# Two transformer layers: other PSUM banks, a third weight-copy slot, single tile loads, moments mixed into a combination, and more dummy products

### What is the reference?

```python
x = x + softmax_attention(layernorm(x))    # 16 heads of 16, biases on q, k, v and out
x = x + moe0(layernorm(x))                 # 8 experts, top 2, I = 176, and a shared expert, I = 704, with a sigmoid gate
x = x + lightning_attention(layernorm(x))  # linear attention with per-head decay, as below
x = x + moe1(layernorm(x))                 # 8 experts, top 1 by sigmoid, I = 512

# moe0:      sum_k w_k * down_e(silu(gate_e(x)) * up_e(x)) + shared(x) * sigmoid(x @ sgw)
# lightning: scores = (q k^T) * decay ; o = scores v + (q * q_decay) S ; S = blk_decay * S + (k * k_decay)^T v
# moe1:      out[t] = max_prob[t] * down_e(silu(gate_e(x[t])) * up_e(x[t])), e = argmax
```

### Which lines change?

- Linear attention's first projections use other banks: keys 4 and 5 (from 2 and 3), queries 6 and 7 (from 4 and 5), values 2 and 3 (from 6 and 7), turned keys 4 and 5 (from 6 and 7).
- Copies of down weights get a third slot, in a part of `XT`. Copy i now waits for the tile three before it, not two. Gate and up copies keep two slots.
- The rows of a loaded tile of the second experts come in one DMA with a stepped source, where there were two.
- In `combine`, the moments of a tile follow its second addition at once; `aggregate` is split off and called at the end of `combine`.
- The dummies at the start become 40 (from 36), and five more follow each of the two groups of first transposes.

```diff
--- before.py
+++ after.py
@@ -135,7 +135,7 @@
 
 
 NQ = 4 * UN + LAG + 4
-WARM = 36
+WARM = 40
 BULK = 12
 TAIL_BANKS = (3, 4, 5, 0, 1, 2)
 SCORE_BANKS = 4
@@ -153,15 +153,15 @@
     for kt in range(KT):
         u.add(("xt", 2, 0, kt), 3 * kt)
     for m in range(KT):
-        u.add(("k1", 0, m), 2 + m)
+        u.add(("k1", 0, m), 4 + m)
     for m in range(KT):
-        u.add(("q1", 0, m), 4 + m)
+        u.add(("q1", 0, m), 6 + m)
     for pr in range(2):
-        u.add(("v1", 0, pr), 6 + pr)
+        u.add(("v1", 0, pr), 2 + pr)
     for kt in range(KT):
         u.add(("xt", 2, 1, kt), kt)
     for pr in range(2):
-        u.add(("kt", 0, pr), 6 + pr)
+        u.add(("kt", 0, pr), 4 + pr)
     for bank in range(SCORE_BANKS):
         u.at["sc", bank] = (bank, u.count[bank])
     for m in range(KT):
@@ -340,7 +340,8 @@
         row_of = part(R3, 0, FOUND, T * P)
         copies = {"eg": [part(W, 1024 * i, KT, I1) for i in range(2)],
                   "eu": [part(R3, 1024 * i, KT, I1) for i in range(2)],
-                  "ed": [part(R3, 2048 + 1024 * i, I1 // P, H) for i in range(2)]}
+                  "ed": [part(R3, 2048 + 1024 * i, I1 // P, H) for i in range(2)]
+                  + [XT[:, 0, :].rearrange("p (k h) -> p k h", k=I1 // P)]}
         gu0 = part(R4, 0, KT, E, GU0)
         da0 = part(R4, 5632, E, H)
         db0 = part(R4, 7680, E, H)
@@ -435,7 +436,7 @@
         in_ffn1 = sem("in_ffn1")
         in_gate1 = sem("in_gate1")
         zeroed = sems("zeroed", 2)
-        copied = {kind: sems(f"copied_{kind}", 2) for kind in ("eg", "eu", "ed")}
+        copied = {kind: sems(f"copied_{kind}", n) for kind, n in (("eg", 2), ("eu", 2), ("ed", 3))}
         consts = sem("consts")
         iotas = sem("iotas")
         vector_step = sem("vector_step")
@@ -606,10 +607,11 @@
                     h = halves_of(j)[1][1]
                     copied_expert[i] = sp.value_load(owner[1][0:1, h:h + 1], min_val=0, max_val=E - 1)
                 for kind in kinds:
-                    if i >= 2:
-                        wait_filled(sp, (kind, 1, j - 2))
-                    sp.dma_start(copies[kind][i % 2], sources[kind][:, :, bass.ds(copied_expert[i], 1), :])\
-                        .then_inc(copied[kind][i % 2], 16)
+                    n = len(copies[kind])
+                    if i >= n:
+                        wait_filled(sp, (kind, 1, j - n))
+                    sp.dma_start(copies[kind][i % n], sources[kind][:, :, bass.ds(copied_expert[i], 1), :])\
+                        .then_inc(copied[kind][i % n], 16)
 
             def expert_tiles(n, nt, k, bufs):
                 rows, out = bufs[0], bufs[5]
@@ -623,10 +625,9 @@
                         sp.dma_start(rows[:, j % ring, :], sorted_x[n][P * j:P * j + P, :])\
                             .then_inc(sorted_loaded[n][j % ring], 16)
                         return
-                    for c, (kind, h) in enumerate(halves_of(j)):
-                        first = rows_of_half(kind, h)
-                        sp.dma_start(rows[SUB * c:SUB * c + SUB, j % ring, :], sorted_x[n][first:first + SUB, :])\
-                            .then_inc(sorted_loaded[n][j % ring], 16)
+                    first, second = [rows_of_half(kind, h) // SUB for kind, h in halves_of(j)]
+                    sp.dma_start(rows[:, j % ring, :], sorted_x[n].rearrange("(n r) h -> n r h", r=SUB)
+                                 [first:second + 1:second - first]).then_inc(sorted_loaded[n][j % ring], 16)
 
                 sp.wait_ge(scattered[n], 16 * T * k)
                 if n == 1:
@@ -1058,6 +1059,9 @@
                         wait_drained(dve, keys[t % TB // 2])
                     k = step(v.bn_stats(stats[:, t, :], X[:, t, :]))
                 dve.wait_ge(vector_step, k)
+                aggregate(n, b, pr)
+
+            def aggregate(n, b, pr=None):
                 for t in norm_at(n, b, pr)[1]:
                     if t > norm_at(n, b, pr)[1][0]:
                         step(k)
@@ -1307,7 +1311,7 @@
                     v.tensor_tensor(hh[:, j % 2, 0:hw], up, sg[:, j % 2, 0:hw], ALU.mult).then_inc(drained[bank], 1)
 
                 def finish(j):
-                    dve.wait_ge(sorted_loaded[1][j % 8], 32 * (j // 8 + 1))
+                    dve.wait_ge(sorted_loaded[1][j % 8], 16 * (j // 8 + 1))
                     if j >= 4:
                         dve.wait_ge(out_sent[j % 4], 16 * (j // 4))
                     row = rows[:, j % 8, :]
@@ -1349,7 +1353,11 @@
                         dve.wait_ge(added, i)
                     v.scalar_tensor_tensor(X[:, t, :], bufs0[6][:, i, :], weight[k][:, t:t + 1], X[:, t, :],
                                            ALU.mult, ALU.add).then_inc(added, 1)
-                dve.wait_ge(added, 2 * TB * (b + 1))
+                    if k:
+                        dve.wait_ge(added, i + 1)
+                        done = step(v.bn_stats(stats[:, t, :], X[:, t, :]))
+                dve.wait_ge(vector_step, done)
+                aggregate(2, b)
 
 
             normalise_pairs(1, "o")
@@ -1367,7 +1375,6 @@
                     return
                 if c:
                     combine(0)
-                    take_moments(2, 0)
                     scale_rows(2, 0)
                 for pr in range(2):
                     bank = wait_filled(dve, ("sd", c, pr))
@@ -1392,7 +1399,7 @@
             shared_expert(1, range(EARLY, MS))
             wait_drained(dve, ("sd", 1, 1))
             combine(1)
-            normalise(2, 1)
+            scale_rows(2, 1)
 
 
             def take_v1(b, pr):
@@ -1486,7 +1493,7 @@
         def _(pe):
             t_ = nc.tensor
 
-            def transposes(n, b):
+            def transposes(n, b, dummies=0):
                 for kt in range(KT):
                     bank = wait_free(pe, ("xt", n, b, kt))
                     for t in range(TB):
@@ -1494,6 +1501,8 @@
                             pe.wait_ge(xn_done, T * n + TB * b + t + 1)
                         ins = t_.transpose(ps[:, bank, tok(t)], XN[:, TB * b + t, P * kt:P * kt + P], identity[:])
                     ins.then_inc(filled[bank], 1)
+                    if dummies:
+                        keep_warm(("qk", 0), dummies)
 
             def turn_pair(n, b, pr):
                 bank = wait_free(pe, ("xp", n, b, pr))
@@ -1546,7 +1555,7 @@
 
             pe.wait_ge(consts, 2)
             keep_warm(("xt", 0, 0, 0), WARM)
-            transposes(0, 0)
+            transposes(0, 0, 5)
             for kt in range(KT):
                 wait_drained(pe, ("xt", 0, 0, kt))
             for i in range(4):
@@ -1691,7 +1700,7 @@
                         elif c == 0:
                             out.append(w[:, :, bass.ds(expert[j], 1), :])
                         else:
-                            out.append(copies[kind][i % 2])
+                            out.append(copies[kind][i % len(copies[kind])])
                     return out
 
                 def half_products(j, kind, out, lhsT, w):
@@ -1706,13 +1715,14 @@
                     return ins
 
                 def wait_copied(kind, i):
-                    pe.wait_ge(copied[kind][i % 2], 16 * (i // 2 + 1))
+                    n = len(copies[kind])
+                    pe.wait_ge(copied[kind][i % n], 16 * (i // n + 1))
 
                 def turn_rows(i):
 
                     ring = (4, 8)[n]
                     if n == 0 or i >= FOUND:
-                        pe.wait_ge(sorted_loaded[n][i % ring], (16, 32)[n] * (i // ring + 1))
+                        pe.wait_ge(sorted_loaded[n][i % ring], 16 * (i // ring + 1))
                     bank = wait_free(pe, ("ex", n, i))
                     for kt in range(KT):
                         if n == 1 and i < FOUND:
```

### What does the profiler show before the change?

The page is one execution under the profiler, slowest core; times in us unless marked ns, Lnnn a source line. Parts: engine busy times, 40 slices in busy tenths (PEclk is TensorE's granted clock), DMA queues, the critical chain, the costliest instruction groups (busy, mean ns, idle before and its releaser), DMA issues.

```text
span 447.5 us, 6998 instructions
## 1 busy us (share of the span) xinstructions
PE 416.0 (93%) x2408; PEld 231.0 (52%) x2408; DVE 236.0 (53%) x545; ACT 166.7 (37%) x345; POOL 88.5 (20%) x101
## 2 busy tenths in 40 slices
PE   6988898999899799999999999899989998999993
PEld 5553222233422464566777756575666674354442
DVE  5399987987672247222222215787579542233331
ACT  2603766766479632103434375142202221211110
POOL 3496100000000001750000027830000051111112
PEclk9999999999999999998999999999999899999999
DMA  7249697553144820638997223263000035876530
GB/s 214 70 110 119 115 121 166 162 142 94 59 137 142 296 61 0 200 107 274 295 319 263 72 73 105 70 223 167 0 1 1 1 120 179 268 236 204 158 102 9
DMA packets 37849, 61.05 MB, mean 136 GB/s; under 512 B 5685, under 2 KB 24887, under 8 KB 37688
## 3 DMA queue, kind: packets, MB, share of 16 engines
q1 hardware_dynamic: 35080, 53.25, 42.1%
q0 software_dynamic: 2736, 7.35, 4.8%
HBM read 39.63 MB, written 15.03 MB: 122 GB/s over the span
## 4 chain that ended last, share of the span: by engine, by line
PE 68%; DVE 14%; issue 5%; DMA 5%; POOL 4%; SPq 2%; ACT 1%; POOLq 0%; DVEq 0%; ACTq 0%
PE ps L1509 28%; PE ps L1704 13%; DVE MX L1117 6%; PE ps L1624 5%; PE ps L1605 3%; POOL sorted_x L766 3%; PE ps L1570 3%; PE ps L1753 2%; DMA R<-NMT 2%; PE ps L1525 2%; PE ps L1724 2%; SPq L538 2%; PE ps L1897 2%; PE ps L1495 2%; PE ps L1920 1%
## 5 line engine op out<-in xcount | busy, mean ns | idle before, releaser
L1117 DVE TENSOR_REDUCE MX<-ps 128x1 f32<-128x512 f32 x128 | 79.6, 681 | 8.6 <-PE ps L1570 8.6
L870 ACT ACTIVATE R<-ps 128x512 f32<-128x512 f32 x128 | 66.7, 604 | 26.2 <-PE ps L1605 26.1
L1704 PE MATMUL ps<-R 128*64 (+2 forms) x364 | 63.9, 482 | 2.6 <-DMA R<-in_ffn 1.3
L766 POOL DMA_INDIRECT sorted_x<-rows_all,slot x24 | 23.6, 984 | 195.0 <-DVE slot L1255 129.8
L1307 DVE TENSOR_TENSOR R<-ps,R 128x176 f32<-128x176 f32 (+1 forms) x35 | 16.2, 462 | 77.4 <-ACT R L940 42.7
L1509 PE MATMUL ps<-R 128*128 x184 | 56.1, 430 | 0.7 <-issue 0.7
L1570 PE MATMUL ps<-R 96*128 96x512 bf16 x128 | 47.3, 382 | 4.5 <-DVE MX L1117 2.6
L1605 PE MATMUL ps<-R 99*128 99x512 bf16 x128 | 45.4, 380 | 3.9 <-DMA R<-NMT 2.2
L1704 PEld LDWEIGHTS ps<-R 128*64 128x64 f32 x364 | 27.0, 137 | 36.2 <-issue 29.3
L1509 PE MATMUL ps<-XT,R 128*128 128x512 f32 x88 | 40.5, 616 | 0.0
L1509 PEld LDWEIGHTS ps<-R 128*128 128x128 f32 x184 | 32.2, 194 | 7.6 <-issue 1.6
(11 more groups left out here) (206 smaller groups left out, 538.7 us busy)
## 6 DMA issues: line engine op xcount, KB each, us to landing
R<-in_ffn SPq DMA_DIRECT2D x26, 512.0 KB, 4.8
R<-in_ffn SPq DMA_DIRECT2D x20, 352.0 KB, 3.2
R<-in_gate SPq DMA_DIRECT2D x1, 4096.0 KB, 14.7
sorted_x<-blank SPq DMA_DIRECT2D x6, 514.0 KB, 6.0
R<-sorted_x SPq DMA_DIRECT2D x24, 128.5 KB, 2.8
R<-R SPq DMA_DIRECT2D x48, 64.0 KB, 2.6
R<-R SPq DMA_DIRECT2D x24, 128.0 KB, 6.0
sorted_x<-blank SPq DMA_DIRECT2D x12, 256.0 KB, 2.1
```

The lines of the kernel that those rows point to most:

```text
L766: g.indirect_dma_start(sorted_x[n], bass.IndirectOffsetOnAxis(ap=slot[:, k, t:t + 1], axis=0), rows_all[:, t, 0:(H, ROW)[n]], None).then_i ...
L870: s.activation(PT[:, i % NPT, :], ps[:, bank, :], ACT.Exp, scale=1.0 / HD ** 0.5)\
L1117: v.reduce_max(MX[:, u, h, qt:qt + 1], ps[:, bank, :], AX.X).then_inc(drained[bank], 1)
L1704: ins = t_.matmul(out[SUB * c:SUB * c + SUB, :], lhsT[:, P * k + SUB * c:P * k + SUB * c + SUB], ws[c][:, k], start=k == 0, stop=k == w.sh ...
```

### How fast was the old version?

| what | value |
|---|---|
| time, median of 3 runs | 447.12 us (446.03 to 448.12) |
| profiled execution, its own time | 449.23 us |
| its span in the profile | 447.5 us |
| PE (TensorE matmul) busy | 416.0 us (93%) |
| DVE (VectorE) busy | 236.0 us (53%) |
| ACT (ScalarE) busy | 166.7 us (37%) |
| POOL (GpSimd) busy | 88.5 us (20%) |
| chain that ended last | PE 68%, DVE 14%, issue 5%, DMA 5%, POOL 4%, SPq 2% |

### What was expected?

TensorE was taken to bound the kernel nearly everywhere (93% busy). Terms of 1.3 + 0.25 + 1.0 = 2.55 us off 447.12 gave about 444.6 us, between 443.1 and 447.0.

### Faster or slower?

New time over old: 1.0324, so slower.

The changed kernel takes 461.86 us (median of 4 runs, 459.57 to 467.62), the kernel before 447.62 us in the same comparison. The ratio is 1.0324, 95% interval 1.0275 to 1.0374: 14 us slower, where 444.6 us was predicted. One of the four runs of the changed kernel (467.62 us) was in a slow state, and the ratio is taken from the other three.

The account below looks back on a forecast made before the run.

Parts of the forecast that it names:

- single loads: Loads of the second experts' rows: one DMA per tile relieves a queue that TensorE isn't waiting for; zero gain.
- The start: First transposes and projection: dummies hold TensorE's clock, saving 1.7 us, but delay projections 0.4 us; 1.3 us gained, carried on.
- Mixing moments into the combination: In the combination: the same VectorE operations stay in a row, so zero change.
- The banks: Linear attention's first projection: 1.06 us bank wait avoided, about 0.5 us reaches first key scaling, 0.25 us remains.
- The third slot: End of the kernel: the last copy of down weights is issued a pair of tiles earlier; 1.0 us gained.

### Why was the prediction wrong?

**The main cause.** The second experts' rows now come in one DMA per tile, whose source is two blocks of 64 rows a step apart. For the tiles whose halves don't lie next to each other (2 to 5, and 11) that DMA runs on two of 16 DMA engines: share 0.13, 50 GB/s, with two packets of one row under way at a time. So 257 KB take about 5 us (tile 3's rows were turned 5.0 us after tile 2's), where each half in a DMA of its own, 128.5 KB, landed in 2.8 us. The loads of tiles 2 to 5 come one behind the other (the share stays at 0.13 with two of them issued), at the start of a stage that needs them at once, and TensorE idled 11.6 us in three waits. The kernel before with nothing but this load took 464.09 us against 447.21 us (ratio 1.034). The changed kernel with nothing but this load undone took 446.71 us, 15 us less than with it. Neither the jump nor the size of the transfer is to blame: with a single load of the same 257 KB a tile, taken as 16 pieces of 8 rows with gaps between them, the kernel took 445.67 us and no load was waited for. (Rows then go to other halves of tiles, and the amount of work is the same.) With 4 pieces of 32 rows it took 453.68 us in one run, at a share of 0.26.

**The step that failed.** The prediction put single loads at zero because "single loads relieve a queue that TensorE isn't waiting for". The queue part was true: with two loads a tile the sync queue spent 10 us on 16 issues and no turned row waited for it. But the step looked at how often DMAs are issued and not at how one DMA is carried; it took for granted that a load of twice the bytes would run as wide as before. The Trainium skill, "DMA: Bandwidth & Descriptors", section "Why a DMA increments its semaphore by 16 and not by 1", states that the number of engines is the largest one up to 16 that divides, on both sides, the size of the slowest dimension larger than 1. That rule gives 2 for the source of 2 x 64 rows, and this case's traces agree: a share of 0.13 with 2 pieces, 0.26 with 4 and 1.02 with 16. Only the source was varied here. Where the two halves are neighbours the step is one block and 128 rows lie in a row. In the changed kernel the loads of tiles 0 and 1, which are of that kind, are issued right behind those of tiles 2 and 3, and the window from 378.5 to 379.0 us shows a share of 1.08 and 383 GB/s, which is read as theirs. So the same line of code is wide for some tiles and narrow for others, which the diff doesn't show.

**What the stall drew after it.** The time lost is more than the waits. The profiled spans of the changed kernel and of the one with the loads put back differ by 460.6 - 445.4 = 15.2 us, of which the waits are 11.6 us. TensorE's clock was granted at 0.50 after the idle stretches (1.00 before them), and slower work makes most of the rest: the 32 products behind the second wait took 8.47 us against 7.09 us, the 8 transposes of hidden rows behind the third 1.91 us against 1.04 us, and the 64 products after them 11.26 us against 10.54 us, 3.0 us in all. The sync queue was held up too: its first eight loads took 17.1 us to issue, and the first weight copy went out at 390.49 us, against 383.64 us with the loads put back.

**The start** was forecast as 1.3 us gained by dummies that hold the clock, "carried on". The first half is right: the clock held at 1.00 in the profile with the dummies, the first 16 product records took 7.11 us against 8.79 us, and the first maxima started 1.5 us earlier (22.29 against 23.76 us). Most of it was not carried on: the addition of the attention's first output started at 112.83 us against 113.35 us, 0.5 us earlier. Even that isn't clear of the spread between executions: with a single load of 4 pieces and the same dummies it started at 113.48 us, with one of 16 pieces at 112.42 us. In between stands a transfer of row maxima that lands at 71.57 us against 72.12 us, behind the moves in the same queue: in the changed kernel it was under way for 7.60 us, in the kernel before for 7.10 us.

**Mixing moments into the combination** was forecast as free. It costs 0.4 us each of the two times, in these two profiles: from its first addition to the end of its aggregation the second combination took 8.7 us in the changed kernel (285.76 to 294.48 us) and 8.3 us in the kernel before (287.64 to 295.95 us). Lines of VectorE's timeline in the first combination, changed kernel first:

```profile
274.28 0.43 DVE L1358 BATCH_NORM_STATS2 stats<-rows_all 128x6 f32<-128x256 f32 x1
274.62 1.06 DVE L1354 SCALAR_TENSOR_TENSOR rows_all<-R,weight,rows_all 128x256 f32<-128x256 f32 x2
275.72 0.43 DVE L1358 BATCH_NORM_STATS2 stats<-rows_all 128x6 f32<-128x256 f32 x1
```

```profile
275.43 4.03 DVE L1350 SCALAR_TENSOR_TENSOR rows_all<-R,weight,rows_all 128x256 f32<-128x256 f32 x8
279.50 1.41 DVE L1059 BATCH_NORM_STATS2 stats<-rows_all 128x6 f32<-128x256 f32 x4
```

A tile costs 1.44 us (274.28 to 275.72); with each kind in one row it costs 1.01 us for a pair of additions (4.03 / 4) and 0.35 us for a moment (1.41 / 4), 1.36 us in all. Over four tiles and the aggregation the first combination took 0.4 us more as well. In the code the moment now waits for the addition just in front of it; that this wait, no longer hidden by another tile's work, is what costs is read from these rows and was not run by itself.

**The banks** were forecast at 0.25 us and gave nothing that can be told from zero. From the second combination's start to the next block's first key projection the run with the loads put back needed 15.3 us (285.60 to 300.87 us) and the kernel before 14.8 us (287.64 to 302.48 us), and the 0.4 us more are the mixed combination. The 1.06 us wait for the bank is gone. The gain of about 0.5 us at the first key scaling did arrive: it starts 2.75 us after the scaling of the norm's rows (295.06 to 297.81 us) in the changed kernel and 3.19 us after it (296.53 to 299.72 us) in the kernel before. But the state products now wait 0.40 us for the decayed queries, and that takes all of it, where the forecast left 0.25 us.

**The third slot** was right in mechanism, and 1.0 us was a little too much: from the last pair's first gate product to its first down product it is 12.0 us with the slot (438.09 to 450.10 us) and 12.8 us without (424.17 to 437.01 us), 0.8 us gained. The forecast counted from the end of the first copy of hidden rows, at 436.0 us. With the slot the products start 0.84 us after the start of these copies (449.26 to 450.10 us), which in the kernel before would be 436.2 us.

**What is left of the gains.** 0.5 for the start, 0.8 for the slot and -0.8 for the combination are 0.5 us, and the measured difference without the stepped load is 447.21 - 446.71 = 0.5 us, with an interval from 2.3 us gained to 0.4 us lost. Of the 2.55 us forecast, four fifths did not come even without the stepped load. The profiled spans of these two (447.5 and 445.4 us) stand 2.1 us apart instead, as the kernel before lost about 1.7 us more in a stretch at a lower clock at 164 us: 32 product records, 16 of the router and 16 of the shared expert, took 10.62 us there, and 8.92 us both in the changed kernel and with its loads put back. The kernel before with only the stepped load, which lacks the new dummies too, took 8.92 us, so that stretch belongs to one execution and not to the change. With the stepped load in both, the kernels with and without the rest of the change took 461.86 and 464.09 us, 2.2 us apart, and their intervals overlap. The terms for the start, the combination, the slot and the banks were read from traces and not run by themselves.

### What carries over to other kernels?

When DMAs are merged, look at the outermost dimension of the source as well as at the number of bytes: two pieces on the outside made a narrow transfer here, even though 128 partitions were filled. A DMA share that stands at a small fixed value while something waits (0.13 for 2 engines of 16, 0.26 for 4) is the sign of it in a profile. Price each merged transfer by bytes over the engines that it will have, above all where a stage starts with it, and count an idle stretch of TensorE with the slower products that follow.

### What did the runs show of the hardware?

- A load of two pieces ran at 50 GB/s (share 0.13) and one of four pieces at 99 GB/s (0.26), 25 GB/s for each engine; with 16 pieces it was 304 GB/s at a share of 1.02.
- Two narrow loads issued 0.6 us apart did not use more engines than one does: from 375.5 to 377.5 us the share stayed at 0.13 with the loads of tiles 2 and 3 both issued.
- Wide DMAs behind the narrow ones came later too: 512 KB weight copies issued behind the stepped loads of two pieces landed in 10.8 us in the median, against 6.8 us in the kernel before and 8.6 us behind loads of 16 pieces. One single issue of a stepped load took 5.19 us of the sync queue's time, where the longest issue of a load in the kernel before took 0.96 us.
- One addition of the second combination took 2.9 us in place of 0.48 us, in both kernels. In the kernel before it ran from 287.64 to 290.55 us, and GpSimd masked the decay table from 288.24 to 290.26 us; in the changed kernel the mask (286.40 to 288.41 us) fell into the long addition too. No run told whether that is the cause.
